# Layer 0's attentions in eight steps with new engine orders, and layer 1's gating spread over four turns

## The chip, the cores and the metric

The kernel runs on one core of a Trainium2 chip. The metric is the device time of one execution in microseconds (us). Before the change three runs took 1637.66 us in the median, 1635.74 at least and 1640.35 at most.

## What is computed

Two layers over a batch of 128 sequences of 32 tokens with 128 features (x), with a context of 257 rows of 128 features for each sequence (ctx_1024). Each line below adds its result to x after a layer normalisation. All of it is float32.

```python
x = x + _L0_xattn_ref(_layernorm(x), ctx_1024, 32, ...)   # one head, softmax over the 32 largest of 257 scores
x = x + _L0_attn_ref(_layernorm(x), ...)                  # 16 heads of 8, rotary embedding, 32 tokens
x = x + _L0_ffn_ref(_layernorm(x), ...)                   # top-1 of 8 experts, capacity per expert
x = x + _L1_xattn_ref(_layernorm(x), ctx_1024, ctx_1024, ...)  # 16 heads over 257 rows
x = x + _L1_attn_ref(_layernorm(x), ...)                  # RMS norm, 16 heads of 64, 32 tokens
x = x + _L1_ffn_ref(_layernorm(x), ...)                   # top-2 of 8 experts, weighted
```

The change touches lines 1 and 2 (with the router's logits of line 3), and in line 5's stage the top-2 gating of line 6.

## The kernel before, in words

The 128 sequences are 32 groups of four, so that a group is one tile of 128 rows (4 sequences x 32 tokens) and 128 features. The stages follow each other; in each, every engine has its own instruction stream, written out by hand as a function `slot` that lists steps, and the engines meet only at semaphores.

**Layer 0's attentions** (`attend_layer0`, line 225) are a software pipeline over the groups. In slot s the engines work on seven groups at once (`groups`, line 308): `w_` = s+1 is normalised; `x` = s gets its queries and scores (the scores of one group against its four contexts, 128x257); `t` = s-1 goes through the top-32 search; `u` = s-2 gets the masked softmax weights, the weighted sums over the context, the value and output projections and the second normalisation; `a` = s-3 has the self attention's queries, keys and values, the rotary embedding, the scores and their exponentials; `z` = s-4 has the weighted sums, the output projection, the third normalisation and its transpose; `l` = s-5 gets the router's logits. The first 5 and the last slots are written out, the others run in a loop of two slots for two halves of the double buffers; there are 37.

What the engines do in a slot:
- TensorE (`slot`, line 509) does all products and transposes. A `turn...` step is a transpose, `self_queries_keys` are four products with two passes each into PSUM tile `pQ`, `self_values` 16 small products into `pQ`, `self_scores` 16 small ones of 32x32 by 128 into `pQ`. `turn_z` and `logits` write to `pO`, the tile of the self sums, so `turn_self_weights` (line 478) waits for the copy of the logits of the group before. `pB` (line 264) holds one transpose.
- ScalarE (line 601) copies PSUM to SBUF between the products and does both exponentials.
- GpSimd (line 657) adds an epsilon and raises to a power for each of three norms (lines 215 and 217), adds the output bias, spreads the rotated keys over four heads (`spread_keys`, line 644, 128x512), and copies normed rows.
- VectorE (line 779) does the top-32 search: four times `largest` (MAX8, the eight largest of 257, line 685) and `mark` (a value load and MATCH_REPLACE8, line 692); the weights (line 703); the last context row's part of the sums (`sums_with_last`, line 706); the products with the rotary table (line 729) and their sum (`rotated`, line 735); the maxima and differences of the self scores (lines 742, 746); the reciprocals (lines 715, 752) and the scaling of the self sums (line 756); the two additions to x (lines 720, 763); three norms' statistics, moments and scaling (lines 206, 211, 221); and the copy of the logits (`keep_logits`, line 777).
- SP starts the loads, for each group one for the scores (`load_scored`, line 336, after the scores of the group two before) and five for the sums (`load_summed`, line 342, after `sums_with_last` of the group two before). In the first 16 slots expert weights and zero rows are moved besides.

**Layer 1's self attention** (`self_layer1`, line 1947) is a pipeline over the same 32 groups, one turn per group. TensorE runs keys, scores, sums and the projection; VectorE the softmax, a transpose, the additions and norms. The top-2 gating of the experts that follow is done in batches of four groups (two for the last) inside these turns, on VectorE: `choose` (line 2331, 12 small instructions, the two largest logits of a token) at the end of turn j = 0, `weigh` (line 2360, counts of tokens and the two weights) at the end of turn 1, with its exponentials on ScalarE (`gate_exps`), `place` (line 2423, the slot of each token in its expert's rows) in turn 2 between the copy of the sums and the scaling of the norm. The ranks that `place` reads are two products on TensorE (`ranks`) into `pR`, which is a part of the scores' PSUM tile; so in turn 3 TensorE waits, ahead of its scores, until `place` has read them. GpSimd scatters the rows of a group to DRAM with two indirect writes (`scatter`, line 2249), eight turns behind. The first 5 turns are written out, a loop of six takes four turns each, and the last three are written out.

## Time and profile before

| | us |
|---|---|
| median of three runs | 1637.66 |
| lowest, highest | 1635.74, 1640.35 |
| the profiled execution | 1639.49 |
| its span, first to last instruction | 1637.7 |
| VectorE (DVE) busy | 1084.7 (66%) |
| TensorE (PE) busy, matmuls | 1376.9 (84%) |
| ScalarE (ACT) busy | 813.4 (50%) |
| GpSimd (POOL) busy | 664.5 (41%) |
| layer 0's attentions | 0 to 382 of the span |
| layer 1's self attention | about 1116 to 1500 of the span |

How to read it: times in the trace are microseconds from the first instruction. A timeline line gives the start, the length, engine, line, operation, output and inputs, and in brackets how long the engine sat idle before it and which instruction ended that. Bars of one engine can overlap, as an instruction starts while the one before drains; a busy sum is therefore not a floor. The granted clock of TensorE is a share of 2.4 GHz; its lower level is 1.2 GHz.

### The profile page before, as it was taken

To read this page: it belongs to the slowest core of one execution; us is meant where nothing else is said; L and a number is where in the kernel's file an instruction comes from. 1 tells how busy PE (TensorE), PEld (TensorE's weight loads), DVE (VectorE), ACT (ScalarE), POOL (GpSimd) and SP (SyncE) were. 2 spreads that over 40 slices of the span, in tenths; PEclk is the share of its full clock that TensorE was granted. 3 is DMA by queue.
4 is the path that set the end of the run, shared out by engine and by line. 5 is a ranking of instruction groups with operands and counts; after the bars stand their busy time and mean duration, and the time that the engine had idled before them with its cause. 6 is when DMAs were issued, how large, how long until landed. Compare 5 with 4: busy or idle time off the path is not lost. (4 is left out here: it accounts for less than half of the span.)

```text
span 1637.7 us, 44907 instructions
## 1 busy us (share of the span) xinstructions
PE 1376.9 (84%) x14646; PEld 1024.5 (63%) x14646; DVE 1084.7 (66%) x3490; ACT 813.4 (50%) x2368; POOL 664.5 (41%) x1261
## 2 busy tenths in 40 slices
PE   3888888877849959999999999987999999994981
PEld 2666666664537836666666666655777777774970
DVE  3788888864402248777787777875677777774433
ACT  2455555542313337777777777763344344431640
POOL 1344444431253514444444444442224344334773
PEclk9999999987969969999999999998999999996995
DMA  5455543300011132222212212110000000001435
GB/s 180 158 177 176 180 157 109 123 17 1 25 58 33 45 109 60 74 71 61 71 59 74 71 61 71 58 43 3 1 4 13 10 13 13 10 14 56 114 84 163
DMA packets 86292, 115.46 MB, mean 71 GB/s; under 512 B 12418, under 2 KB 64650, under 8 KB 86096
## 3 DMA queue, kind: packets, MB, share of 16 engines
q1 hardware_dynamic: 79536, 102.55, 19.9%
q0 software_dynamic: 6688, 12.07, 2.3%
q8 instruction: 35, 0.57, 0.1%
q14 instruction: 33, 0.27, 0.1%
HBM read 78.97 MB, written 37.32 MB: 71 GB/s over the span
## 5 line engine op out<-in xcount | busy, mean ns | idle before, releaser
L1728 ACT ACTIVATE c_pr<-c_pS,c_nm 128x257 f32<-128x257 f32 x512 | 238.2, 471 | 97.4 <-DVE c_nm L1864 97.4
L1864 DVE TENSOR_REDUCE c_nm<-c_pS 128x1 f32<-128x257 f32 (+1 forms) x384 | 173.2, 505 | 42.6 <-PE c_pS L1608 42.5
L2180 ACT ACTIVATE s_k<-s_pK 128x512 f32<-128x512 f32 x128 | 76.4, 597 | 180.6 <-PE s_pK L2077 180.6
L1612 PE MATMUL c_pT<-cst,c_pr 128*128 128x128 f32 x1024 | 162.2, 283 | 0.0
L2077 PE MATMUL s_pK<-s_hT,AH 128*128 128x128 f32 x1024 | 139.1, 286 | 0.5 <-ACT s_hT L2175 0.5
L2077 PEld LDWEIGHTS s_pK<-s_hT,AH 128*128 128x128 f32 x1024 | 125.5, 197 | 21.4 <-ACT s_k L2180 18.2
L1612 PEld LDWEIGHTS c_pT<-cst,c_pr 128*128 128x128 f32 x1024 | 110.8, 141 | 37.7 <-issue 37.7
L2098 PE MATMUL s_pM<-BH,s_uT 128*128 128x128 f32 x1024 | 123.7, 280 | 4.7 <-DVE LG L2329 4.7
L2098 PEld LDWEIGHTS s_pM<-BH,s_uT 128*128 128x128 f32 x1024 | 119.5, 195 | 7.4 <-DVE LG L2329 7.4
L1873 DVE COPY c_prT<-c_pT 128x512 f32<-128x512 f32 x128 | 88.5, 691 | 23.6 <-PE c_pT L1612 18.2
L1608 PE MATMUL c_pS<-c_ks,c_qq 32*128 32x257 f32 x1024 | 92.7, 431 | 13.2 <-POOL c_qq L1780 8.6
L1728 ACT ACTIVATION_READ_ACCUMULATOR c_pr<-c_pS,c_nm 128x1 f32 x512 | 100.6, 196 | 0.0
L1599 PEld LDWEIGHTS c_pM<-wsq,c_ctxT 128*128 128x128 f32 x512 | 67.9, 193 | 48.7 <-ACT c_ks L1722 39.0
L1599 PE MATMUL c_pM<-wsq,c_ctxT 128*128 128x128 f32 x512 | 92.6, 304 | 2.6 <-ACT c_ks L1722 0.6
L1441 POOL DMA_INDIRECT rows_out<-f_yb,f_token_of x78 | 76.6, 982 | 35.9 <-issue 19.5
L215 POOL TENSOR_TENSOR a_n_ve<-a_n_mv,cst 128x1 f32<-128x1 f32 x96 | 18.2, 190 | 178.1 <-DVE a_n_mv L211 178.1
L1619 PE MATMUL c_pO<-c_prT,c_vs 128*32 128x128 f32 x2048 | 82.7, 279 | 1.5 <-ACT c_prT L1743 1.0
L1594 PE MATMUL c_pM<-c_ctxT,wsq 128*128 128x257 f32 x256 | 80.5, 397 | 1.4 <-DVE c_vs L1868 1.4
L1608 PEld LDWEIGHTS c_pS<-c_ks,c_qq 32*128 32x128 f32 x1024 | 40.7, 184 | 60.3 <-ACT c_pr L1728 36.8
L1743 ACT ACTIVATE c_prT<-c_pT 128x512 f32<-128x512 f32 x128 | 76.2, 595 | 1.4 <-PE c_pT L1612 1.4
L1722 ACT ACTIVATE c_ks<-c_pM,vec 128x257 f32<-128x257 f32 x128 | 61.5, 481 | 24.6 <-PE c_pM L1594 24.0
L2257 POOL DMA_INDIRECT rows_in<-HH,slots x64 | 64.3, 1004 | 21.9 <-issue 19.8
(360 smaller groups left out, 3292.0 us busy)
## 6 DMA issues: line engine op xcount, KB each, us to landing
rows_in<-c_blank SPq DMA_DIRECT2D x32, 520.0 KB, 3.1
a_ctxT<-in_ctxT SPq DMA_DIRECT2D x32, 514.0 KB, 3.6
c_ctxT<-in_ctxT SPq DMA_DIRECT2D x128, 128.5 KB, 2.2
a_ctxN<-in_ctxR SPq DMA_DIRECT2D x32, 512.0 KB, 4.2
f_hb<-rows_in SPq DMA_DIRECT2D x39, 130.0 KB, 2.3
f_w<-in_f_w SPq DMA_DIRECT2D x16, 256.0 KB, 3.4
f_back<-rows_out SPq DMA_DIRECT2D x16, 256.0 KB, 5.4
rows_in<-a_zero SPq DMA_DIRECT2D x7, 322.5 KB, 4.5
```

What stands on the lines that cost most here:

```text
L1441: pool.indirect_dma_start(rows_out, bass.IndirectOffsetOnAxis(ap=token_of[:, i, j:j + 1], axis=0), yb[:, i % RB, j, :], None, bounds_check ...
L1594: pe.matmul(pM[:, 0:S], w("wk1"), ctxT[:, b, :], start=True, stop=True).then_inc(k_done.sem, 1)
L1599: mm = pe.matmul(pM[:, c * D:(c + 1) * D], ctxT[:, b, c * P:(c + 1) * P], w("wv1"), start=True, stop=True)
L1608: pe.matmul(pS[:, c, 0:S], qq[r, b % 2, :, :], ks[r, b % 2, :], start=True, stop=True).then_inc(s_done.sem, 1)
L1612: mm = pe.transpose(pT[:, c, j, :], pr[:, b % 2, j, c * P:(c + 1) * P], k("ident"))
L1619: mm = pe.matmul(pO[j * T:(j + 1) * T, b, :, :], vs[:, b, c, j * T:(j + 1) * T], prT[:, b % 2, c, j, :], start=(c == 0), stop=(c == SC - 1 ...
L1728: act.activation(pr[:, b % 2, c, :], pS[:, c, 0:S], ACT.Exp, bias=nm[:, c:c + 1], accum_out=den[:, b % 2, c:c + 1]).then_inc(e_ready.sem, 1)
L1864: dve.tensor_reduce(nm[:, c:end], pS[:, c:end, 0:S], AX.X, ALU.max, negate=True).then_inc(max_ready.sem, 1)
L1873: dve.tensor_copy(prT[:, b % 2, 1, :, :], pT[:, 1, :, :]).then_inc(pT1_ready.sem, 1)
L2077: mm = pe.matmul(pK[:, c % 2, i, :], AH[:, c * HK + i, :], hT[:, p, :], start=True, stop=True)
L2098: mm = pe.matmul(pM[:, 0, :], uT[:, h, :, :], BH[:, h, :], start=(h == 0), stop=(h == H - 1))
L2180: act.activation(k2[:, c * HK:(c + 1) * HK, :], pK[:, c % 2, :, :], ACT.Copy).then_inc(k_ready.sem, 1)
```

## The change

In layer 0 the step `a` is split: queries, keys and rotary embedding stay in `a`, while scores, exponentials and values become a step `b` one slot later; everything behind moves one slot, to 38 slots in all, the first six written out. `turn_z` and `logits` write to `pB`, now four transposes wide; `hT2` gets two halves; the copy of the logits goes from VectorE to ScalarE and the sum of the rotated halves from VectorE to GpSimd. The orders of TensorE, ScalarE and VectorE are written anew. Several waits follow from that: `turn_a` for the logits' copy, `self_queries_keys` and `self_values` for the differences of the scores, `turn_self_weights` for the addition to x instead of the logits' copy, `self_sums` for the values.

In layer 1 `choose` is cut in two for turns 0 and 1, `weigh` into counting (turn 2) and weights (turn 3), `place` into its first instruction (turn 3, at its old place in the turn) and its last three (turn 0 of the next batch, ahead of the sums of exponentials); the ranks move from turn 2 to turn 3, the gating's exponentials from turn 1 to turn 2. The last batches keep whole steps. The scatter runs ten turns behind instead of eight, with two groups in each of the last two turns. The first batch of turns is taken out of the loop.

```diff
-                return [g if 0 <= g < G else None for g in range(s + 1, s - 6, -1)]
+                return [g if 0 <= g < G else None for g in range(s + 1, s - 7, -1)]
...
-            def turn_a(a):
+            def turn_a(a, l):
                 pe.wait_ge(n2.h_ready.sem, n2.h_ready.at(a))
-                turn(pB[:, :], n2.h[:, :]).then_inc(h2T_done.sem, 1)
+                if l is not None:
+                    pe.wait_ge(lg_ready.sem, lg_ready.at(l))
+                turn(pB[:, 0, :], n2.h[:, :]).then_inc(h2T_done.sem, 1)
...
-            def self_queries_keys(a):
+            def self_queries_keys(a, p):
                 pe.wait_ge(h2T_ready.sem, h2T_ready.at(a))
+                if later(a):
+                    pe.wait_ge(sd_ready.sem, sd_ready.at(a - 1))
...
-            def self_values(a):
+            def self_values(a, p):
+                pe.wait_ge(sd_ready.sem, sd_ready.at(a))
...
             def self_scores(a):
                 pe.wait_ge(kq_ready.sem, kq_ready.at(a))
-                pe.wait_ge(vq_ready.sem, vq_ready.at(a))
+                if later(a):
+                    pe.wait_ge(vq_ready.sem, vq_ready.at(a - 1))
...
                 if later(z):
-                    pe.wait_ge(lg_ready.sem, lg_ready.at(z - 1))
+                    pe.wait_ge(x2_ready.sem, x2_ready.at(z - 1))
...
             def self_sums(z):
                 pe.wait_ge(seT_ready.sem, seT_ready.at(z))
+                pe.wait_ge(vq_ready.sem, vq_ready.at(z))
...
-            def slot(w_, x, t, u, a, z, l, p, r):
+            def slot(w_, x, t, u, a, b, z, l, p, r):
+                run(turn_self_weights, z)
+                run(self_scores, b)
+                run(turn_x, x)
                 run(logits, l)
-                run(turn_x, x)
-                run(turn_a, a)
-                run(turn_self_weights, z)
                 run(turn_weights, u)
-                run(self_queries_keys, a)
+                run(self_sums, z)
+                run(lambda a: turn_a(a, l), a)
                 run(lambda u: sums(u, p, r), u)
-                run(self_sums, z)
+                run(lambda a: self_queries_keys(a, p), a)
+                run(turn_self_sums, z)
                 run(turn_sums, u)
-                run(self_values, a)
-                run(turn_self_sums, z)
-                run(sums_by_values, u)
                 run(queries, x)
                 run(self_project, z)
+                run(sums_by_values, u)
+                run(queries_by_keys, x)
                 run(project, u)
-                run(queries_by_keys, x)
-                run(self_scores, a)
                 run(lambda x: scores(x, p, r), x)
+                run(lambda b: self_values(b, p), b)
                 run(turn_z, z)
...
+            def slot(w_, x, t, u, a, b, z, l, p, r):
                 run(turned_self_weights, z)
                 run(normed_x, x)
+                run(keep_logits, l)
+                run(turned_weights, u)
+                run(lambda a: normed_a(a, p), a)
                 run(sums, u)
+                run(turned_self_sums, z)
                 run(turned_sums, u)
-                run(turned_self_sums, z)
+                run(queries, x)
                 run(sums_by_values, u)
-                run(queries, x)
-                run(self_values, a)
+                run(queries_by_keys, x)
                 run(exponentials, t)
-                run(queries_by_keys, x)
+                run(self_exponentials, b)
+                run(self_values, b)
                 run(scores, x)
                 run(normed_z, z)
-                run(self_exponentials, a)
...
+            def rotated(a):
+                pool.wait_ge(rot_ready.sem, rot_ready.at(a))
+                if later(a):
+                    pool.wait_ge(ss_done.sem, ss_done.at(a - 1))
+                carry(pool, ctx)
+                pool.tensor_tensor(qk[:, :, :].rearrange("p a t -> p (a t)"), rot[:, 0, :, :].rearrange("p n t -> p (n t)"),
+                                   rot[:, 1, :, :].rearrange("p n t -> p (n t)"), ALU.add).then_inc(qk_ready.sem, 1)
...
+            def slot(w_, x, t, u, a, b, z, l, p, r):
                 run(lambda g: n1.gpsimd(pool, g), w_)
                 run(add_bias, x)
+                run(rotated, a)
                 run(spread_keys, a)
                 run(lambda g: n3.gpsimd(pool, g), z)
                 run(lambda g: n2.gpsimd(pool, g), u)
...
                 run(weights, u)
-                run(keep_logits, l)
                 run(largest(0), t)
+                run(self_maxima, b)
+                run(lambda g: n1.vector_rows(dve, x_of(g)), w_)
+                run(self_below_max, b)
+                run(mark(0), t)
                 run(inverse_sum, u)
-                run(mark(0), t)
+                run(self_inverse_sums, z)
+                run(lambda g: n1.vector_moments(dve, g), w_)
+                run(lambda u: sums_with_last(u, p, r), u)
+                run(self_sums, z)
                 run(largest(1), t)
...
+                run(rotate, a)
+                run(scale_w, w_)
                 run(mark(1), t)
...
+                run(add_self_output, z)
                 run(largest(2), t)
...
+                run(rows_z, z)
                 run(mark(2), t)
...
+                run(lambda g: n3.vector_moments(dve, g), z)
                 run(add_output, u)
                 run(negated_max, t)
...
                 run(rows_u, u)
+                run(lambda g: n2.vector_moments(dve, g), u)
+                run(largest(3), t)
+                run(scale_z, z)
                 run(mark(3), t)
...
                 run(lambda g: n2.vector_scale(dve, x_of(g), g), u)
...
-                if j == 3:
-                    pe.wait_ge(places.sem, places.at(b, 1))
+                if follows(j, b):
+                    pe.wait_ge(places.sem, places.at(b - 1, 1))
...
-                if j == 2:
+                if j in (3, "place"):
                     ranks(b)
...
-                if 8 <= g:
-                    scatter(g - 8)
+                if 10 <= g < G - 2:
+                    scatter(g - 10)
+                elif g >= G - 2:
+                    scatter(2 * g - 40)
+                    scatter(2 * g - 39)
...
+                if follows(j, b):
+                    place_chosen(b - 1)
                 dve.wait_ge(se_ready.sem, se_ready.at(g))
                 dve.tensor_reduce(ssum[:, :], se[:, :, :], AX.X, ALU.add).then_inc(sum_ready.sem, 1)
...
-                if j == 2:
+                if j == 3:
+                    place_all(b)
+                elif j == "place":
                     place(b)
...
                 if j == 0:
+                    choose_first(b)
+                elif j == 1:
+                    choose_second(b)
+                elif j == 2:
+                    count(b)
+                elif j == 3:
+                    weigh_both(b)
```

## Rows read from the trace of the kernel before

**Rows 1.** Busy time by stretches (count): PE, PEld, DVE, ACT, POOL; clock, DMA, GB/s.

```profile
68.00:345.00 277.00, 224.32 (x4132) 173.75 (x4131) 244.90 (x941) 144.34 (x431) 123.41 (x267) 1.00 0.46 148
345.00:380.00 35.00, 22.69 (x334) 17.33 (x333) 14.62 (x51) 9.49 (x24) 9.31 (x21) 0.74 0.01 1
```

**Rows 2.** Timeline of VectorE in one steady slot of layer 0's attentions.

```profile
199.42 0.68 DVE L729 TENSOR_TENSOR a_rot<-a_pQ,cst 128x512 f32<-128x512 f32 x1
...
201.14 0.42 DVE L735 TENSOR_TENSOR a_qk<-a_rot 128x256 f32<-128x256 f32 x1
201.47 0.42 DVE L685 MAX8 a_top<-a_work 128x8 f32<-128x257 f32 x1
202.08 0.39 DVE L221 TENSOR_SCALAR a_n_h<-X,a_n_mv,a_n_rstd 128x128 f32 x1 [0.18 <-POOL a_n_rstd L217]
202.65 0.29 DVE L763 TENSOR_TENSOR X<-a_pO,X 128x128 f32 x1 [0.18 <-PE a_pO L499]
203.09 0.29 DVE L206 BATCH_NORM_STATS2 a_n_stats<-X 128x6 f32 x1 [0.15 <-DVE X L763]
...
206.66 0.17 DVE L777 COPY LG<-a_pO 128x8 f32 x1
206.88 0.43 DVE L685 MAX8 a_top<-a_sc 128x8 f32<-128x257 f32 x1
...
207.46 0.09 DVE L692 MATCH_VALUE_LOAD a_work<-a_top,a_sc 128x8 f32 x1
207.54 0.41 DVE L692 MATCH_REPLACE8 a_work<-a_top,a_sc 128x257 f32<-128x257 f32 x1
208.10 0.43 DVE L685 MAX8 a_top<-a_work 128x8 f32<-128x257 f32 x1
...
208.75 0.41 DVE L692 MATCH_REPLACE8 a_work<-a_top,a_work 128x257 f32<-128x257 f32 x1
209.43 0.35 DVE L711 SCALAR_TENSOR_TENSOR a_cs<-a_ctxL,a_pr,a_pU 128x128 f32<-128x128 f32 x1 [0.27 <-PE a_pU L432]
209.69 0.68 DVE L729 TENSOR_TENSOR a_rot<-a_pQ,cst 128x512 f32<-128x512 f32 x1
```

**Rows 3.** Timeline of TensorE in the same slot.

```profile
201.32 0.33 PE L396 MATMUL a_pO<-cst,a_o 128*128 128x128 f32 x1
...
202.02 0.49 PE L499 MATMUL a_pO<-wsq,a_oT 128*128 128x128 f32 x2
...
207.65 1.06 PE L455 MATMUL a_pQ<-a_hT,wsq 128*128 128x128 f32 x8
```

**Rows 4.** Groups of GpSimd instructions by line: busy, mean ns, idle before.

```profile
L646 POOL TENSOR_TENSOR a_kquad<-a_qk,cst 128x512 f32<-128x512 f32 x32 | 33.2, 1037 | 21.7 <-DVE a_qk L735 21.7
...
L641 POOL TENSOR_TENSOR X<-X,bo 128x128 f32 (+1 forms) x32 | 14.4, 449 | 7.5 <-DMA X<-in_x 7.5
```

**Rows 5.** Instructions of the scores' tile: first max of each group, first and last start.

```profile
L685 DVE MAX8 a_top<-a_sc x32: 421/428/429, 22.3 to 340.0; 128x8 f32<-128x257 f32 x32
```

**Rows 6.** Timelines: TensorE in an early slot, VectorE at the stage's end.

```profile
39.71 2.07 PE L455 MATMUL a_pQ<-a_hT,wsq 128*128 128x128 f32 x8
...
381.98 0.17 DVE L777 COPY LG<-a_pO 128x8 f32<-128x8 f32 x1 [1.53 <-PE a_pO L507]
```

**Rows 7.** Timeline of VectorE in layer 1's self attention: turns' starts, last scaling.

```profile
1257.83 0.69 DVE L2440 TENSOR_REDUCE s_smax<-s_pS 128x16 f32<-128x512 f32 x1 [1.43 <-PE s_pS L2083]
...
1268.41 0.69 DVE L2440 TENSOR_REDUCE s_smax<-s_pS 128x16 f32<-128x512 f32 x1 [1.50 <-PE s_pS L2083]
...
1302.55 0.69 DVE L2440 TENSOR_REDUCE s_smax<-s_pS 128x16 f32<-128x512 f32 x1 [1.43 <-PE s_pS L2083]
...
1489.98 0.34 DVE L221 TENSOR_SCALAR s_n_h<-X,s_n_mv,s_n_rstd 128x128 f32<-128x128 f32 x1 [1.29 <-POOL s_n_rstd L217]
```

**Rows 8.** The page's costliest groups: busy, mean ns of one, idle before.

```profile
L2257 POOL DMA_INDIRECT rows_in<-HH,slots x64 | 64.3, 1004 | 21.9 <-issue 19.8
```

More of the change, by code:

```diff
@@ L316, in slots @@
                 for s in (peeled, peeled + 1):
-                    slot(*(i * 2 + g for g in range(s + 1, s - 6, -1)), s % 2, i + s // 2)
-            for s in range(peeled + 2 * pairs, G + 5):
+                    slot(*(i * 2 + g for g in range(s + 1, s - 7, -1)), s % 2, i + s // 2)
+            for s in range(peeled + 2 * pairs, G + 6):
                 slot(*groups(s), s % 2, s // 2)
@@ L2023, in slots, with follows @@
                 slot(g, g % 2, g == 0, False, True, None, None)
-            with eng.Fori(0, 6) as i:
+            for j in range(4):
+                slot(5 + j, (5 + j) % 2, False, False, True, j, 0)
+            with eng.Fori(1, 6) as i:
                 for j in range(4):
                     slot(i * 4 + (5 + j), (5 + j) % 2, False, False, True, j, i)
-            slot(G - 3, 1, False, False, True, 0, 6)
-            slot(G - 2, 0, False, False, False, 1, 6)
-            slot(G - 1, 1, False, True, False, 2, 6)
+            slot(G - 3, 1, False, False, True, "choose", 6)
+            slot(G - 2, 0, False, False, False, "weigh", 6)
+            slot(G - 1, 1, False, True, False, "place", 6)
+        def follows(j, b):
+            return j == "choose" or (j == 0 and not (isinstance(b, int) and b == 0))
         def batch(b):
@@ L2331, in choose, with weigh, place, choose_first @@
             def choose(b):
+                choose_first(b)
+                choose_second(b)
+            def weigh(b):
+                count(b)
+                weigh_both(b)
+            def place(b):
+                place_all(b)
+                place_chosen(b)
+            def choose_first(b):
                 n = batch(b)[1]
@@ L2347, in choose, with choose_second @@
                 dve.tensor_tensor(hot[:, :, 0, :], eq[:, 0:n, :], per_expert(first), ALU.is_equal).then_inc(tops.sem, 1)
+            def choose_second(b):
+                n = batch(b)[1]
+                lg, hot = of_batch(LG, b), of_batch(hot_all, b)
+                per_expert = lambda t: t[:, 0:n].unsqueeze(2).broadcast_to([P, n, E])
+                rank = k("rank").unsqueeze(1).broadcast_to([P, n, E])
                 dve.wait_ge(tops.sem, tops.at(b, 5))
@@ L2358, in choose, with count @@
                 dve.tensor_reduce(first[:, 0:n], eq[:, 0:n, :], AX.X, ALU.max).then_inc(tops.sem, 1)
-            def weigh(b):
+            def count(b):
                 n = batch(b)[1]
@@ L2379, in weigh, with weigh_both @@
                     dve.tensor_tensor(earlier[:, i, :], earlier[:, i - 1, :], pair[:, i - 1, :], ALU.add).then_inc(tally.sem, 1)
+                dve.wait_ge(tally.sem, tally_at(b, n))
+                dve.tensor_tensor(count_all[:, :], earlier[:, n - 1, :], pair[:, n - 1, :], ALU.add).then_inc(carried.sem, 1)
+            def weigh_both(b):
+                n = batch(b)[1]
+                dve.wait_ge(gex_ready.sem, gex_ready.at(b))
+                dve.tensor_reduce(gsum[:, 0:n], gex[:, 0:n, 0:E], AX.X, ALU.add).then_inc(probs.sem, 1)
+                dve.wait_ge(probs.sem, probs.at(b, 1))
+                dve.reciprocal(prob[:, 0:n, 0], gsum[:, 0:n]).then_inc(probs.sem, 1)
                 dve.wait_ge(probs.sem, probs.at(b, 2))
                 dve.tensor_tensor(prob[:, 0:n, 1], gex[:, 0:n, E], prob[:, 0:n, 0], ALU.mult).then_inc(probs.sem, 1)
-                dve.wait_ge(tally.sem, tally_at(b, n))
-                dve.tensor_tensor(count_all[:, :], earlier[:, n - 1, :], pair[:, n - 1, :], ALU.add).then_inc(carried.sem, 1)
                 dve.wait_ge(probs.sem, probs.at(b, 3))
@@ L2421, in block_table, with place_all @@
                 then(dve.tensor_scalar(row_i[:, :], row[:, :], float(E * TOKENS - BR), None, ALU.min))
-            def place(b):
+            def place_all(b):
                 n = batch(b)[1]
@@ L2429, in place, with place_chosen @@
                                   ).then_inc(places.sem, 1)
+            def place_chosen(b):
+                n = batch(b)[1]
                 dve.wait_ge(places.sem, places.at(b, 1))
@@ L2483, in slot @@
                 if j == 0:
+                    choose_first(b)
+                elif j == 1:
+                    choose_second(b)
+                elif j == 2:
+                    count(b)
+                elif j == 3:
+                    weigh_both(b)
+                elif j == "choose":
                     choose(b)
-                elif j == 1:
+                elif j == "weigh":
                     weigh(b)
-                elif j == 2 and isinstance(b, int):
+                elif j == "place":
                     choose(b + 1)
```

67 lines of the change are left out of this document (22 added, 45 removed).

## The prediction

> **What bounds the kernel now.** The profiled execution took 1639.49 us, 1.8 above the median of the runs shown (1637.66), so a sum against it is lowered by 1.8 at the end. I read the busy time by stretches first, then two timelines. In the steady part of layer 0's attentions VectorE is busy 244.9 of 277 us, TensorE 224.3, ScalarE 144.3, GpSimd 123.4, and the granted clock is 1.00, the 2.4 GHz level [rows 1]. That stretch is 27 slots, so VectorE has 9.07 us of bars in a slot of 10.27 (one rotation product to the next, 199.42 to 209.69) [rows 2]. Bars overlap: an instruction that waits for nothing starts about 0.08 before the bar ahead of it ends (201.14 + 0.42 against 201.47). So the slot is VectorE's own order plus the places where that order waits, and that is what to count. Layer 1's self attention is different: its turn is 10.58 us where no gating work lies in it, and four turns of a batch take 44.72 instead of 42.32 [rows 7].
>
> **Layer 0, taken from the slot.** Two instructions leave VectorE: the sum of the rotated halves (0.33 from start to next start) and the copy of the logits (0.22) [rows 2]. The new order puts other work into six waits. Each is start minus (start before + its length - 0.08): the scaling at 202.08 loses 0.27 to GpSimd, the self output 0.26 to TensorE, the statistics 0.23 to the addition ahead of them, the first mark 0.15 to its max (no overlap, counted without the 0.08), the second max 0.23 to its mark, the last-row sum at 209.43 0.35 to the sums on TensorE [rows 2]. Together 1.49. So 10.27 - 0.55 - 1.49 = 8.23.
>
> The new order adds three waits, sized from the same rows. The statistics of the second norm stand one small instruction behind the addition that they need: 0.17. The moments now follow those statistics at once, as the statistics followed the addition at 203.09: 0.23. The last scaling follows them by only largest, scale and mark, and waits on GpSimd: 0.10, below the 0.18 of the same wait at 202.08. 8.23 + 0.50 = **8.73**; I take 8.75.
>
> **What feeds it.** Moved work counts on the engine that gets it.
> - ScalarE gets the logits' copy, third in its order. Its 144.3 us are 5.3 us per slot, so 0.2 more lies beside VectorE.
> - The logits and the turned third norm move to another PSUM tile. The next transposes of self weights no longer wait for the logits' copy, only for the addition of the slot before. In its place the second norm's transpose waits for that copy, and with it the sums behind it on TensorE: the copy stands third on ScalarE at the slot's start, while VectorE has 2.9 us of other work before it needs those sums. Nothing on the path. ScalarE's new wait ahead of the scores' copy is for an exponential that it has already run.
> - GpSimd gets the rotated sum. No row shows 128x256 with two inputs there: 0.449 for 128x128 and 1.037 for 128x512 are the bounds [rows 4]; between them by columns 0.65, which I take. The keys' spreading and then both norms' powers are queued behind it; the slot gives POOL 4.6 + 0.65 us of work in 8.75. At 1.04 the last scaling of the slot comes later by up to 0.4.
> - The Trainium skill, "GPSIMD Engine Reference", section 4.1 Engine selection, says that two-input elementwise work belongs on VectorE, as GpSimd is about twice as slow. By it the sum would take some 0.8 us (an estimate from that page), and the slot about 8.9; the rows of this kernel put it between 0.45 and 1.04.
> - Self queries and keys now wait for the score subtraction of the group ahead (same PSUM tile). From that bar's end to the rotation VectorE has a mark (0.41), a max (0.35), the last-row sum (0.26) and four short ones of 0.1 to 0.2 [rows 2]: some 1.45, an estimate; the eight products take 1.06 [rows 3] and two handovers 0.2. Margin 0.2. Everything behind them on TensorE waits too, the transpose of self sums first.
> - The self output needs, from its transpose to the addition, 1.33 us (201.32 to 202.65, through ScalarE and the product at 202.02) [rows 2, 3]. The new order puts max (0.35), rotation (0.60), scaling (0.31) and mark (0.41) between: 1.6 from the end of the self sums. Margin 0.2.
> - Self scores open the slot on TensorE, so their maxima, third on VectorE, find them done; their keys were spread in the slot before. Their price is the extra slot below.
> - SP's loads keep their conditions; scores and last-row sums release them as before, two slots ahead of use.
>
> So nothing else is longer than 8.75, but two margins are only 0.2. The slot can be 8.45 if my three added waits overlap, and 9.1 if both margins fail. 26 full slots (the last group's first max is at 340.0 [rows 5]): 26 x (10.27 - 8.75) = **-39.5** (-47 to -30).
>
> **Head and tail.** One slot more, eight instead of seven steps. After the last full slot the old tail lasts 42 us, 340.0 to 382.0 [rows 5, 6], with the clock at 0.74 on average [rows 1]: about 10 us per slot that is one chain through all engines. The new tail has one chain more but no logits inside it: **+5** (+3 to +9). In the head the first self queries and keys took 2.07 us at the 1.2 GHz level, ahead of the sums that VectorE waits for [rows 6]; the new order puts the sums first and the values a slot later: **-3** (-6 to 0).
>
> **Layer 1.** The three heavy turns cost 44.72 - 42.32 = 2.40 us per batch [rows 7]. A piece of five to seven small instructions, 0.2 each, fits the 1.4 us that VectorE waits at a turn's start (1.43 at 1257.83). The reading of ranks still stands ahead of the norm's scaling: it costs what the logits' copy does, 0.2, and the two rank products beside it no more. TensorE's wait for it, ahead of the next scores, comes after a transpose that needs that same scaling, so it adds nothing. The three instructions now placed ahead of the sums of exponentials fill the wait there. So 2.1 to 2.2 saved, six batches: **-13** (-14 to -8). Against it: GpSimd scatters two groups instead of one in its last turn, two more indirect writes of 1.00 + 0.34 [rows 8]. GpSimd was already late there: VectorE's last scaling waits 1.29 for its power [rows 7], and the two writes stand ahead of that. **+2.7**, and 0.3 for the tail's counting, now in single file. Layer 1: **-10**.
>
> **Sum.** -39.5 + 5 - 3 - 10 = -47.5: 1592.0 against the profiled execution, 1590 on the scale of the median. With every end on one side it would be 1577 or 1612.
>
> **Rivals.**
> - GpSimd late. If the rotated sum takes its upper bound, or its reads are held up, both power steps and the last scaling slip and the slot is 9.1 to 9.6. For it: a chain of nine steps on GpSimd with the last one due at the slot's end. Against: 0.65 by columns. 26 x 0.6 more: about 1606. Beside it: the Trainium skill, "SBUF — State Buffer", section Who interferes with whom, says that a VectorE instruction with two SBUF inputs contends with a GpSimd instruction that reads SBUF; the weights' product and such ones would then block it. Chance 0.2.
> - Loads late. In the first 16 slots weights are loaded besides; if these slots stayed at 10.27, 16 x 1.5 is given back: 1614. Against: loads are issued two slots ahead and VectorE never waits for one in the steady slots shown. 0.05.
> - A new wait replaces the old ones one for one in layer 0, and only layer 1 gains, less the extra slot: 1637.7 - 10 + 5 - 3 = 1630, or no change with a slot 0.2 longer. 0.05, mostly within 0.3%.
> - Slower: **TensorE becomes the bound**. It has 8.3 us of bars per slot [rows 1], nearly all of 8.75, and now two waits in its middle. If those let the clock drop to 1.2 GHz in the steady slots, as before the head's products, which then took 2.07 instead of 1.06 [rows 3, 6], its work doubles towards 15 us. It ends slower once a slot is over 10.6 (the gains outside are 8 us, 0.3 per slot); with one slot in two at 13, 26 x 0.6 = +16, less 8: 1646. Against: clock 1.00 through the stretch with more idle time than the new order leaves. 0.05.
>
> **How the numbers follow.** Forecast 0.65, GpSimd 0.2, loads 0.05, replaced 0.05, TensorE 0.05. A measurement of this kernel can tell about 0.3%, 4.9 us. Faster by more: 0.65 + 0.2 + 0.05 and a part of the fourth, 0.91; within: 0.04; slower: 0.05. The range reaches from just under the forecast's low end over the first two rivals, 1575 to 1614; the last two cases, 0.1, stay outside, and about as much again for what I have not seen.
>
> **What would show it.** In the new profile the first max of steady slots repeats every 8.5 to 9.1 us; the scaling and self output no longer show waits of 0.18; the rotated sum on GpSimd takes about 0.65; the granted clock stays at 1.00; the tail takes 45 to 50 us; layer 1's four turns take 42.4 to 42.8; VectorE's last scaling there waits about 4 us for GpSimd. A slot above 9.4 proves a chain that I have not seen; one of 10.3 proves the fourth case.

## The result, and the profile after

The changed kernel takes 1594.66 us in the median of eight runs (1591.04 to 1597.76), against 1637.40 for the kernel before in eight runs on the same chip: 0.9738 of it, 95% interval 0.9726 to 0.9749. That is 42.7 us less; forecast were 47.5 less. The profiled execution took 1596.68.

The steady slots come first, read from VectorE's timeline of the changed kernel (columns as in [rows 2]):

```profile
204.23 0.42 DVE L709 MAX8 a_top<-a_sc 128x8 f32<-128x257 f32 x1
204.76 0.69 DVE L761 TENSOR_REDUCE a_smax<-a_pQ 128x16 f32<-128x512 f32 x1
...
206.78 0.12 DVE L211 BATCH_NORM_AGGREGATE a_n_mv<-a_n_stats 128x2 f32<-128x6 f32 x1
207.04 0.35 DVE L735 SCALAR_TENSOR_TENSOR a_cs<-a_ctxL,a_pr,a_pU 128x128 f32<-128x128 f32 x1
...
207.50 0.42 DVE L709 MAX8 a_top<-a_work 128x8 f32<-128x257 f32 x1
208.03 0.69 DVE L753 TENSOR_TENSOR a_rot<-a_pQ,cst 128x512 f32<-128x512 f32 x1
...
211.12 0.29 DVE L206 BATCH_NORM_STATS2 a_n_stats<-X 128x6 f32 x1
211.56 0.18 DVE L211 BATCH_NORM_AGGREGATE a_n_mv<-a_n_stats 128x2 f32<-128x6 f32 x1 [0.15 <-DVE a_n_stats L206]
211.78 0.43 DVE L709 MAX8 a_top<-a_work 128x8 f32<-128x257 f32 x1
212.12 0.33 DVE L221 TENSOR_SCALAR a_n_h<-X,a_n_mv,a_n_rstd 128x128 f32 x1
...
213.31 0.43 DVE L727 SCALAR_TENSOR_TENSOR a_pr<-a_work,a_ex 128x257 f32<-128x257 f32 x1 [0.21 <-issue]
213.67 0.08 DVE L727 DVE_READ_ACCUMULATOR a_pr<-a_work,a_ex 128x1 f32 x1
213.67 0.42 DVE L709 MAX8 a_top<-a_sc 128x8 f32<-128x257 f32 x1
```

One first max to the next is 9.44 us here and 9.18 in the slot before (195.05 to 204.23): 9.31 in the mean, not the 8.75 of the forecast. The reader looks for starts that are later than start, plus length, less 0.08, of the line ahead. The self maxima start at 204.76 instead of 204.57, the last-row sum at 207.04 instead of 206.82, the rotation at 208.03 instead of 207.84. None of the three carries a bracket, although VectorE stands idle for 0.11 to 0.14 behind the bar ahead: about 0.15 is the shortest idle time that gets one in these timelines. In the slot before, the three wait 0.34, 0.23 and 0.18, and only the first has a bracket:

```profile
195.73 0.69 DVE L761 TENSOR_REDUCE a_smax<-a_pQ 128x16 f32<-128x512 f32 x1 [0.26 <-PE a_pQ L480]
```

All three stand for TensorE, whose timeline over the slot from 204.23 is:

```profile
203.37 0.33 PE L396 MATMUL a_pB<-cst,a_n_h 128*128 128x128 f32 x1 [0.81 <-DVE a_n_h L221]
203.54 0.60 PE L396 MATMUL a_pO<-cst,a_se 128*128 128x128 f32 x4
204.07 0.50 PE L480 MATMUL a_pQ<-a_kquad,a_qk 32*32 32x128 f32 x32
...
206.26 0.64 PE L432 MATMUL a_pU<-a_ctxN,a_prT 128*32 128x128 f32 x16
206.84 1.16 PE L459 MATMUL a_pQ<-a_hT,wsq 128*128 128x128 f32 x8
...
210.52 1.06 PE L467 MATMUL a_pQ<-a_avq,a_hT 128*32 128x128 f32 x32
212.50 0.33 PE L396 MATMUL a_pB<-cst,a_n_h 128*128 128x128 f32 x1 [0.93 <-DVE a_n_h L221]
```

TensorE ends the values, stands idle for 0.81 to 0.93, and is released by VectorE's scaling of the third norm (212.12, the line above), almost the last thing that VectorE does in a slot. From that transpose on, its queue runs without a bracket through self scores (ready for the maxima), sums (for the last-row sum) and queries and keys (208.00, for the rotation). So the two engines form a ring: VectorE's late scaling, TensorE's run, VectorE's three readers, and VectorE's own order back to the scaling.

GpSimd, the likeliest rival's place, is in time: the rotated sum takes 0.73, the keys follow, and the last scaling of VectorE waits for nothing.

```profile
208.93 0.73 POOL L664 TENSOR_TENSOR a_qk<-a_rot 128x256 f32<-128x256 f32 x1 [0.70 <-DVE a_rot L753]
209.74 1.04 POOL L669 TENSOR_TENSOR a_kquad<-a_qk,cst 128x512 f32<-128x512 f32 x1
```

By windows, the stretch of steady slots, ten microseconds of it with a lower clock, and the tail (columns as in [rows 1]):

```profile
68.00:300.00 232.00, 205.12 (x3793) 158.25 (x3792) 208.73 (x813) 138.38 (x420) 125.41 (x273) 0.99 0.51 167
84.00:94.00 10.00, 9.03 (x154) 6.94 (x150) 7.98 (x34) 5.53 (x17) 4.90 (x11) 0.87 0.70 217
...
305.00:352.00 47.00, 32.79 (x571) 24.56 (x563) 24.25 (x81) 16.97 (x46) 15.67 (x37) 0.79 0.01 2
```

The granted clock is 1.00 nearly throughout; it fell in two slots (82 to 92 us and 232 to 243), which took 10.48 and 10.60. Ahead of the first TensorE had stood idle for 1.19 and then 0.25, and sums and queries then took 1.08 and 1.56 instead of 0.64 and 1.16. Ahead of the second it had stood idle for 0.93 and 0.23, as in other slots that kept the clock (0.93 at 212.50, above).

The ends of layer 0 (ScalarE's copies of the last logits) and of layer 1 (GpSimd's last power and VectorE's last scaling, as in [rows 7]):

```profile
341.88 0.17 ACT L613 ACTIVATE LG<-a_pB 128x8 f32<-128x8 f32 x1
349.88 0.18 ACT L613 ACTIVATE LG<-a_pB 128x8 f32<-128x8 f32 x1 [0.68 <-PE a_pB L515]
```

```profile
1445.35 0.57 POOL L217 TENSOR_TENSOR s_n_rstd<-s_n_ve,cst 128x1 f32<-128x1 f32 x1
1446.03 0.35 DVE L221 TENSOR_SCALAR s_n_h<-X,s_n_mv,s_n_rstd 128x128 f32<-128x128 f32 x1 [4.03 <-POOL s_n_rstd L217]
```

Where the time went, by the two traces (the profiled executions are 42.8 apart; of the 6.6 in the first eight turns of layer 1, 4.6 go with the granted clock, see the last section):

| stretch | before | after | measured | forecast |
|---|---|---|---|---|
| start to sixth first max | 73.25 | 63.13 | -10.1 | -3 |
| 26 slots, sixth to last first max | 266.7 | 244.1 | -22.7 | -39.5 |
| last first max to last logits | 42.2 | 42.7 | +0.5 | +5 |
| layer 1, first max of turn 0 to that of turn 8 (first batch in it) | 92.5 | 85.9 | -6.6 | -2.2 |
| layer 1, first max of turn 8 to that of turn 28 (five batches) | 223.6 | 214.0 | -9.6 | -10.8 |
| layer 1, last first max to last row index | 31.5 | 34.7 | +3.2 | +3.0 |

### The profile page after: what moved, and what is told of

Its sections match the earlier page's. It is cut to its first block and busy times, and to the rows that moved or that the text cites. A ratio compares the mean times of both kernels' runs of the same rounds, so it can differ in the third digit from the quotient of the medians.

```text
span 1594.9 us, 44968 instructions
## 1 busy us (share of the span) xinstructions
PE 1365.2 (86%) x14646; PEld 1018.3 (64%) x14646; DVE 1066.0 (67%) x3426; ACT 821.2 (51%) x2400; POOL 680.1 (43%) x1293
## 5 line engine op out<-in xcount | busy, mean ns | idle before, releaser
L1801 POOL COPY c_pl<-c_pr 128x4 f32<-128x4 f32 x128 | 24.2, 189 | 115.5 <-ACT c_pr L1741 115.5
```

## The experiments

Times are medians; a ratio is to the kernel before, run beside it, with its 95% interval. "Against the change" is the difference of that ratio from 0.9738, times 1637. Slots are means of two neighbouring steady ones (of four in second_round).

| run | us | ratio | against the change | slot |
|---|---|---|---|---|
| l0_alone | 1604.69 | 0.9809 (0.9794 to 0.9824) | +11.6 | |
| l1_alone | 1627.48 | 0.9937 (0.9922 to 0.9953) | +32.6 | |
| scale_sooner | 1589.44 | 0.9716 (0.9703 to 0.9729) | -3.6 | 9.09 |
| turn_later | 1588.93 | 0.9709 (0.9693 to 0.9725) | -4.7 | 9.08 |
| turns_in_chain | 1599.12 | 0.9779 (0.9749 to 0.9808) | +6.7 | 9.53 |
| turns_in_gap | 1594.50 | 0.9746 (0.9714 to 0.9778) | +1.3 | 9.31 |
| sum_on_vector | 1610.56 | 0.9843 (0.9806 to 0.9879) | +17.2 | 9.67 |
| head_products_first | 1600.61 | 0.9777 (0.9749 to 0.9806) | +6.4 | 9.31 |
| self_exp_first | 1584.02 | 0.9680 (0.9657 to 0.9703) | -9.5 | 8.98 |
| norm_before_writes | 1592.63 | 0.9734 (0.9712 to 0.9756) | -0.7 | 9.31 |
| all_together | 1574.26 | 0.9618 (0.9597 to 0.9640) | -19.6 | 8.82 |
| second_round | 1562.09 | 0.9542 (0.9525 to 0.9560) | -32.1 | 8.37 |

**The two layers apart.** `attend_layer0` of the one kernel was put beside `self_layer1` of the other.

> The new layer 0 with the old layer 1. If the two halves of the change are independent, this gives what layer 0 gave in the trace, 32.1 us (last logits copy from 382.0 to 349.9): 1605. Rival: part of that is lost again before layer 1 starts (its first max came only 30.9 us earlier), then 1606 to 1608. The forecast on record had 37.5 from layer 0 (1600).

> The old layer 0 with the new layer 1. From the trace: 32 turns 15.7 us shorter, the part behind them 3.2 longer, so 12.5 less: 1625. If 1.2 us are lost ahead of layer 1 by this half, 1626. The forecast on record had 10 (1627). Both halves together must give the 42.7 measured; a sum that is off by more than 3 shows that they depend on each other.

Layer 0 alone gives 31.3 (1 - 0.9809 of 1637), layer 1 alone 10.3: together 41.6 of the 42.7. Each of the two is known to about 2.5 either way, and the halves are independent within what can be told. By the times layer 1 did what the forecast said (10), and what is missing lies in layer 0. By the traces it's less clear: of the 10.2 between the profiled executions of l1_alone and the kernel before, 3.0 lie ahead of layer 1's first max, where the instructions are the old ones, and 7.2 behind it.

**Doses on TensorE.** Two more transposes per slot, once inside the run that follows VectorE's scaling, once in the idle time ahead of it.

```diff
# turns_in_chain, turn_x
+                for _ in range(2):
+                    turn(pX[:, 0, :], n1.h[:, :])
                 turn(pX[:, 0, :], n1.h[:, :]).then_inc(hT_done.sem, 1)
# turns_in_gap, turn_z
+                for _ in range(2):
+                    turn(pB[:, 3, :], ident)
                 pe.wait_ge(n3.h_ready.sem, n3.h_ready.at(z))
```

> The changed kernel with TensorE's transpose of the first norm done three times instead of once, so two transposes (0.17 each from start to start) more per slot between the self scores and the sums. Theory (ring through TensorE): the waits for sums and for the queries grow by their whole length, slot 9.31 to 9.6, time +10: 1605. Rival (VectorE's own order is the bound): hidden, 1595 within 2. Rival (TensorE's total work): the same +10, but then also in the kernel with the transposes in the gap.

> The changed kernel with two more transposes of a constant per slot, in front of the transpose of the third norm, where TensorE stands idle for 0.81 to 0.93 us. Theory (ring through TensorE from VectorE's scaling on): they fit the gap, no change, 1595 within 2, and perhaps 2 to 3 less if the shorter gap keeps the granted clock from falling in the slots at 82 and 232 us. Rival (TensorE's total work): +10, 1605.

Inside the run, VectorE's timeline of turns_in_chain:

```profile
208.75 0.12 DVE L211 BATCH_NORM_AGGREGATE a_n_mv<-a_n_stats 128x2 f32<-128x6 f32 x1
209.23 0.35 DVE L737 SCALAR_TENSOR_TENSOR a_cs<-a_ctxL,a_pr,a_pU 128x128 f32<-128x128 f32 x1 [0.36 <-issue]
```

The last-row sum now starts 0.44 late instead of 0.22, and the slot grew by the same 0.22 (9.40 and 9.65 instead of 9.18 and 9.43). Two more transposes cost 0.11 each there, not the 0.17 that I had put, so the slot's growth is all of them. In the gap, TensorE's timeline of turns_in_gap:

```profile
211.65 0.44 PE L396 MATMUL a_pB<-cst 128*128 128x128 f32 x2
212.66 0.33 PE L396 MATMUL a_pB<-cst,a_n_h 128*128 128x128 f32 x1 [0.56 <-DVE a_n_h L221]
```

They filled the idle time, and the slots stayed at 9.18 and 9.43. The same kind of work costs its full length in one place and nothing in the other: neither TensorE's total nor VectorE's order alone sets the slot, but the ring does.

**Cutting the ring.** In scale_sooner VectorE's scaling moves up by one max. In turn_later the transpose waits for the next slot instead, behind the self weights' transposes, so that TensorE's run no longer starts with it.

```diff
# scale_sooner, VectorE
-                run(largest(3), t)
                 run(scale_z, z)
+                run(largest(3), t)
# turn_later, TensorE (ScalarE's normed_z and GpSimd's keep follow)
                 run(turn_self_weights, z)
+                run(turn_z, l)
                 run(self_scores, b)
...
                 run(lambda b: self_values(b, p), b)
-                run(turn_z, z)
```

> VectorE's scaling of the third norm moves ahead of the fourth max, so that TensorE's transpose of it, behind which TensorE's next slot is queued, can start up to 0.36 us sooner. Theory (ring through TensorE: VectorE's scaling releases TensorE's run, whose self scores, sums and queries VectorE waits for by 0.19, 0.22 and 0.19): the slot falls from 9.31 to 8.9 to 9.0, the three waits to 0.2 in all, the time by 9 to 12 us: 1584. Rival (VectorE's own order is the bound, the three waits only stand where another wait would): no change, 1595 within 2. Rival (GpSimd late): the scaling waits 0.3 for its power, no change or slower.

> TensorE's transpose of the third norm moves from the end of a slot to behind the transposes of the self weights in the next, with ScalarE's copy and GpSimd's copies behind it; VectorE's order is unchanged. Theory (ring through TensorE): TensorE's next slot is no longer queued behind VectorE's scaling; its self scores come 0.5 sooner, then held by ScalarE's copy of the values; the slot falls to 8.8 to 8.9, the time by 11 to 14 us: 1582. Rival (VectorE's own order): no change, 1595 within 2. Rival (TensorE's total work is the bound): no change, as no product is removed.

Both made the slot shorter, by 0.22 and 0.23; I had expected 0.3 to 0.5. In scale_sooner the wait of the maxima is gone (209.40, then 209.74, which is the length of the max less 0.08), and those of the last-row sum and the rotation stand at 0.17 and 0.18. VectorE pays for its new order: the mark that now follows its max directly waits 0.23 and the scaling 0.14 to 0.16, where the changed kernel lost 0.12. In turn_later the two waits stand at 0.16 and 0.18 in one slot and at 0.38 and 0.19 in the other, and TensorE's run starts after an idle time again:

```profile
206.17 0.65 PE L396 MATMUL a_pO<-cst,a_se 128*128 128x128 f32 x4 [0.64 <-ACT a_se L591]
```

The releaser has changed: ScalarE's exponentials of the self scores, which in ScalarE's order stand behind those of the search, which wait for VectorE's negated max, as late as the scaling. So a second ring of nearly the same length lay under the first. self_exp_first cuts that too.

```diff
# self_exp_first, ScalarE, on top of turn_later
-                run(exponentials, t)
                 run(self_exponentials, b)
+                run(exponentials, t)
```

> As turn_later, and ScalarE's exponentials of the self scores stand ahead of those of the search (which wait for VectorE's negated max), TensorE's transpose of the third norm stands behind self scores and the first norm's transpose. In turn_later TensorE's slot still began with a wait of 0.64 for these exponentials, and VectorE still waited 0.16 for the sums and 0.18 for the queries. Theory (VectorE hangs on where TensorE's in-order run starts, here by way of ScalarE): that wait on TensorE goes, and with it the two on VectorE; slot 8.7 to 8.8 and 9.0 to 9.2 at the loop's end, time 1578 to 1583. Rival (TensorE's total work, 8.4 us of bars per slot, is the bound by now): slot and waits stay as in turn_later, 1589. Rival (VectorE's own order): the waits go from TensorE to VectorE's own instructions, 1589.

The run also has TensorE's transpose of the third norm behind that of the first, those of the search weights ahead of the logits, and ScalarE's copies in the same order. The slot is 8.74 and 9.23 in turn, 0.10 less than in turn_later in the mean; what each of these moves gave isn't separated. TensorE's wait at the start of its run is gone; the next one in line is for the search weights, in the slot where the loop ends:

```profile
204.35 0.66 PE L396 MATMUL a_pO<-cst,a_se 128*128 128x128 f32 x4
205.18 0.51 PE L480 MATMUL a_pQ<-a_kquad,a_qk 32*32 32x128 f32 x32 [0.18 <-issue]
...
206.65 0.44 PE L396 MATMUL a_pU<-cst,a_pr 128*128 128x128 f32 x2 [0.58 <-DVE a_pr L727]
```

**Undoing one term.** The rotated sum back on VectorE, behind the scaling of the first norm.

```diff
# sum_on_vector, VectorE; GpSimd's step goes
                 run(scale_w, w_)
+                run(rotated, a)
                 run(mark(1), t)
```

> The changed kernel with the sum of the rotated halves back on VectorE, behind the scaling of the first norm. Theory (VectorE is part of every ring): its 0.33 us stand between the rotation and the scaling of the third norm, slot 9.31 to 9.6, +9: 1604; this is then the price of one term of the forecast (0.33 of the 0.55 removed). Rival (GpSimd late, or held up by sharing memory with VectorE): the slot gets shorter or stays, 1590 to 1595.

The slot is 9.67, +0.36 (its bar is 0.43 there). That is the price of this term, and GpSimd, freed of it, gave nothing back: the likeliest rival falls. The time rose by 17 (about 6 either way) where 26 to 31 such steps are about 10: TensorE's idle time ahead of its run grew to 1.17 to 1.30, and the windows show lower clocks in three slots of 10.8 to 11.0 (two of them here, with the slot between):

```profile
85.00:96.00 11.00, 9.66 (x158) 7.40 (x156) 9.10 (x35) 5.54 (x17) 4.23 (x10) 0.84 0.67 204
96.00:106.00 10.00, 8.37 (x163) 6.40 (x168) 9.12 (x37) 5.61 (x17) 4.60 (x11) 1.00 0.38 136
106.00:117.00 11.00, 9.68 (x186) 7.34 (x185) 9.02 (x37) 5.73 (x18) 4.25 (x11) 0.84 0.70 214
```

The later slots (9.54 and 9.79) had the same idle times of 1.17 to 1.30 ahead of them at a clock of 1.00, so the idle time alone doesn't say when the clock falls.

**The head.** Self queries and keys ahead of the sums for the first three groups, as in the old order.

```diff
# head_products_first, TensorE
+                early = isinstance(a, int) and a < 3
+                if early:
+                    run(lambda a: self_queries_keys(a, p), a)
                 run(lambda u: sums(u, p, r), u)
-                run(lambda a: self_queries_keys(a, p), a)
+                if not early:
+                    run(lambda a: self_queries_keys(a, p), a)
```

> The changed kernel with the self queries and keys ahead of the sums on TensorE, as in the old order, for the first three groups alone. The head gained 10 us against a forecast of 3. Theory (in the head TensorE's products stand ahead of the sums that VectorE waits for, at 2 us each at the lower clock): the slots of the third to fifth group get 1 to 3 us longer each, +4 to +6: 1600. Rival (the head gained from the values, a slot later and behind the scores, or from the shorter slots as such): +0 to +1.5, 1595.

The third to fifth slot take 10.36, 12.71 and 10.08 instead of 9.50, 8.19 and 8.77, +6.7 in all, unevenly. The second is the largest: there the products wait for ScalarE's and VectorE's work of the slot first and then run at the lower clock level, with the sums behind them (TensorE's timeline of that kernel):

```profile
49.58 2.04 PE L459 MATMUL a_pQ<-a_hT,wsq 128*128 128x128 f32 x8 [0.91 <-DVE a_sd L769]
51.55 1.08 PE L432 MATMUL a_pU<-a_ctxN,a_prT 128*32 128x128 f32 x16
```

In the changed kernel the same products took 1.13 at 48.12, behind sums of 0.64. The windows of that slot, in this run and in the changed kernel:

```profile
47.60:60.30 12.70, 10.41 (x114) 7.73 (x114) 7.53 (x29) 4.40 (x13) 3.66 (x7) 0.56 0.59 194
46.20:54.40 8.20, 6.90 (x115) 4.99 (x115) 7.32 (x30) 4.51 (x13) 3.67 (x7) 1.00 0.81 267
```

How much of the 6.7 is the order and how much the clock isn't separated by this run. In l0_alone, where layer 0 is the changed one, the second of these slots took 9.10 at a clock of 0.81; against it the difference is 5.8.

**Layer 1's end.** GpSimd's last power moves ahead of most of the writes that can still come after it.

```diff
# norm_before_writes, GpSimd (three groups scattered in turn G - 2, one in the last)
             copies(G - 2)
-            for g in range(G - 8, G - 4):
+            for g in range(G - 8, G - 5):
                 scatter(g)
             n6.gpsimd(pool, G - 1)
```

> The changed kernel with GpSimd's last norm power of layer 1 moved from behind sixteen to behind fewer of the indirect writes, and three of the four late groups scattered one turn sooner. Theory (VectorE's last scaling waits 4.03 us for GpSimd, whose writes stand ahead of it): that wait falls to under 1, the stretch from the last first max of layer 1 to the last row index from 34.7 to 31 to 32, the time by 2.5 to 4: 1591. Rival (the last writes, not the row indices, set the start of the next stage): the wait goes, the time falls by under 1.

The wait falls from 4.03 to 0.17, the stretch from 34.7 to 30.7, and the next stage's first copy comes 34.4 after the last first max instead of 38.4, and the end of the span 168.4 instead of 172.3. The traces agree with 4 us; the medians show only 0.7, with intervals of 3.6 us either way for this run and 1.9 for the changed kernel, so the time by itself settles nothing.

**All together, and once more.** all_together adds to self_exp_first the layer 1 part, a loop of four slots, and an order of VectorE in which no step follows directly on the one that it needs. second_round then moves three steps that its trace named.

```diff
# all_together, VectorE: what moved (lines at the old places not shown)
                 run(self_maxima, b)
+                run(lambda g: n2.vector_scale(dve, x_of(g), g), a)
...
                 run(rows_z, z)
+                run(negated_max, t)
                 run(mark(2), t)
                 run(lambda g: n3.vector_moments(dve, g), z)
                 run(add_output, u)
+                run(largest(3), t)
                 run(rows_u, u)
+                run(mark(3), t)
                 run(lambda g: n2.vector_moments(dve, g), u)
                 run(scale_z, z)
# second_round, TensorE, then ScalarE
+                run(turn_z, l)
                 run(self_scores, b)
                 run(turn_x, x)
-                run(turn_z, l)
...
+                run(normed_z, l)
                 run(normed_x, x)
-                run(normed_z, l)
...
+                run(scores, x)
                 run(self_values, b)
-                run(scores, x)
```

> self_exp_first and norm_before_writes together, a loop of four slots instead of two, and VectorE's order changed so that none of the search steps, statistics and moments follows directly on what it needs (0.13, 0.18, 0.23 and 0.12 lost in the changed kernel), the second norm's scaling at the start of the next slot. Theory (what is left over VectorE's own 7.9 us are waits on TensorE, its own latencies and the branch): slot 8.4 to 8.6, time 1565 to 1573. Rival (TensorE's total work): slot 8.7 or more, time 1577 to 1582, with idle time gone from TensorE and waits on it in VectorE.

> all_together with three places moved: TensorE's transpose of the third norm between the transposes of the self weights and the self scores, where TensorE stood idle for 0.17; ScalarE's copy of it ahead of that of the first norm, as TensorE's logits waited 0.21 for it; and ScalarE's copy of the search scores ahead of that of the self values, as VectorE's first max waited 0.28 for it. Theory (TensorE's in-order run is now the whole of the slot, 8.81 us of which 0.38 are idle): the slot falls by these 0.38 to 8.4 to 8.5, the time by 8 to 12: 1563 to 1566. Rival (only VectorE's wait at the first max bounds, and TensorE's idle time just moves on): 8.6, 1569. Rival (TensorE's products take the place of the idle time later in the slot): 8.8, 1574.

all_together went the rival's way: 8.82, though its 1574 us lie between the two forecasts. In the slot from 203.54 to 212.37 VectorE's own waits are gone but for 0.07 to 0.08 at the marks, and in their place it waits 0.36 for TensorE ahead of the last-row sum, 0.17 ahead of the rotation, and 0.37 for ScalarE's copy ahead of the first max. second_round took nearly all of the idle time out: 8.37. Its windows show TensorE's bars filling the stretch:

```profile
68.00:280.00 212.00, 209.44 (x3894) 164.30 (x3885) 201.88 (x831) 141.52 (x431) 128.46 (x278) 1.00 0.57 183
```

This version takes 1562.09 us, 0.9542 of the kernel before (0.9525 to 0.9560), and beats both kernels.

## Why the prediction was right, and where it wasn't

The direction and the rough size held, 42.7 against 47.5, but not by the parts: the slots gave 16.8 less than forecast, and the head gave 7.1 more and the tail cost 4.5 less, which made up for most of it. Part of the number is luck. Of the 42.8 between the two profiled executions, layer 0 gave 30.9 up to layer 1's first max (forecast 37.5) and layer 1 7.3 at an equal clock (forecast 10); the other 4.6 lie in layer 1's first turns and go with the granted clock there, which no term of the forecast has. With one trace of each kernel, it isn't known how much of the 42.7 between the medians is of this kind.

- **The slot, 8.75 against 9.31.** By the same count as in the forecast, VectorE's work without waits fell from 8.06 to 7.56, by 0.50 (forecast 0.55). The waits fell from 2.16 to 1.69: 0.68 on TensorE, 0.59 of its own latencies, 0.28 between the value loads and their marks, 0.14 for the loop's branch. The forecast had 0.50 for own latencies and scaling, nothing for TensorE or the branch (0.06 per slot lies in pieces too small to list). About 0.35 of small waits that it had left in its 8.23 (ahead of the logits' copy, the first max and the marks) went too. So +0.68 +0.14 +0.09 -0.35 = +0.56.
- **The step that failed** is "Self scores open the slot on TensorE, so their maxima, third on VectorE, find them done", and with it "Nothing on the path" of the sums and the margin of 0.2 of the queries. Each product's own inputs were indeed there in time: the score differences that the queries wait for ended at 206.24, the queries started at 206.84. What came late was the queue. TensorE's run starts behind a transpose that waits for VectorE's scaling; I had followed that scaling up to GpSimd, and not on to TensorE. The doses show it: +0.22 for 0.22 inside the run, 0 for 0.44 in the gap. In the terms of the sum, 0.50 was added for new waits and nothing for these, which measured 0.68.
- **The other margin**, the self output's, held: its addition waits for nothing in the slots shown. Of my three added waits, the statistics (0.17) and the moments (0.23) came as sized; the last scaling's wait on GpSimd did not come, and a max behind the moments lost 0.12 instead.
- **The rotated sum on GpSimd**, 0.65 forecast, took 0.73. The Trainium skill, "GPSIMD Engine Reference", section 4.1 Engine selection, calls GpSimd about twice as slow for two-input elementwise work; the trace agrees roughly, 0.73 against 0.43 on VectorE in sum_on_vector, 1.7 times. Its advice for VectorE would have cost 0.36 per slot here, as GpSimd had the time. Whether VectorE's instructions with two SBUF inputs held its reads up, as the rival in the forecast had it, no run separates; all 32 of these sums took 0.72 to 0.73.
- **Clock.** The forecast had the clock at 1.00; a lower one came back in two steady slots, for 2.9 us in all: 10.48 and 10.60 against 9.04 and 9.18 at the same places in l0_alone. It's the rival "TensorE becomes the bound" in small, but what brings it on stays open: in l0_alone the idle times ahead of the first of these slots are the same (1.20 and 0.25) and the clock stayed at 1.00, and the second slot had no more idle time ahead of it than others. The slots without it give 9.31.
- **Head, -10.1 against -3.** The step counted the products of one group once. But those of the next group stood ahead of the sums in the slot behind it too (11.83 before, 8.19 after), and 1.45 of the 10.1 is simply the first steady slot. head_products_first gives back 6.7 in three slots. The size is uncertain, as one trace stands for each kernel: with the changed layer 0 the sixth first max came at 63.1 here, but at 62.3 in norm_before_writes; with the old one at 73.3 in the kernel before, but at 70.5 in l1_alone. That makes 7 to 11, and the granted clock is part of it: the fourth slot took 8.19 at 1.00 here and 9.10 at 0.81 in l0_alone.
- **Tail, +0.5 against +5.** A chain per slot more was right, but I priced it at the old 10 us. The last two copies of logits are 8.00 apart; in the kernel before 9.86. The new order shortens that chain too.
- **Layer 1.** 9.6 for five batches, 1.91 each against 2.1 to 2.2; the end +3.2 against +3.0, with VectorE's last scaling waiting 4.03 as forecast. With the first batch (2.0 at an equal clock, 87.9 in l0_alone against 85.9), 0.5 lost in the last three turns and 3.7 from the last first max to the end of the span, layer 1 gave 7.3 instead of 10: each batch a little less and the end a little more.

## What to carry to other kernels

Where each engine runs its own fixed order, follow every released step on to the queue behind it: an instruction that looks at its own inputs alone is late as soon as the head of its queue waits, and a step placed at the end of one engine's slot opens another's. Short waits have no bracket in the timeline (here those up to 0.14), so compare starts with start plus length along the whole slot. Before the difference of a stretch is put down to a change, compare the granted clock of the stretch in both traces. To find out which order binds, put the same small work once into the suspected run and once into the idle time ahead of it, and when a ring is cut, expect another of nearly the same length under it.

## What the runs showed of the hardware

- The slot that ends the loop is 0.26 us longer than the other in the changed kernel (VectorE [0.21 <-issue] above), and 0.49 longer in self_exp_first (9.23 against 8.74). With four slots in a loop this comes half as often, and in all_together all four slots are equal (8.80 to 8.83).
- The first eight turns of layer 1 took 85.9 us in the changed kernel and in scale_sooner, but 90.1 to 90.5 in l1_alone, all_together and second_round, whose layer 1 turns are the same; the old ones took 92.5 in the kernel before and 87.9 in l0_alone. These 4.2 to 4.6 us come and go with the granted clock. Ten microseconds in the first turn and ten where the fifth ends, in the kernel before and then in the changed one:

```profile
1121.00:1131.00 10.00, 6.50 (x43) 5.31 (x46) 5.69 (x16) 4.03 (x8) 1.28 (x3) 0.83 0.00 0
1171.00:1181.00 10.00, 7.36 (x38) 5.18 (x38) 5.72 (x11) 3.21 (x8) 4.33 (x4) 0.67 0.01 2
1090.00:1100.00 10.00, 6.54 (x54) 4.56 (x53) 6.29 (x17) 4.11 (x8) 1.29 (x3) 1.00 0.01 2
1140.00:1150.00 10.00, 7.59 (x64) 6.33 (x68) 7.45 (x20) 2.48 (x6) 3.42 (x5) 1.00 0.01 2
```

  The same split holds over all fourteen traces: a clock of 1.00 at both places in the eight that took 85.9 (87.9 with the old turns), and 0.71 to 0.83 in the first turn in the six that took 90.1 or more. As kernels with the same turns stand on both sides, they aren't counted to the change. What decides the clock there, no run settles.
